# An eight-batch conditioned transformer block: order of VectorE's work in a unit, middle batches written out, order of the maxima and of the DMA queue

## What was changed

On VectorE a unit begins with the jobs and the low half `e_lo` of the unit before, then the head's sums (`norm`), the first maximum, layer norm and weight pieces, and the other maxima. On SyncE, GpSimd, ScalarE and TensorE as well as VectorE the middle batches are written out with Python's range in place of the hardware loop. TensorE makes the job M behind the merging of a head and the first score tile of its unit. SyncE's order of stores, loads and chunk writes differs, and in the last batch the weight pieces stand in other units.

```diff
--- before.py
+++ after.py
@@ -168,7 +168,7 @@
 TILES = {kind: score_tiles(kind) for kind in JOBS}
 SCORES_WITH_V = 3
 W1_PIECES = [(4, 0), (4, 1)] + [(k, half) for k in range(NK - 1) for half in range(2)]
-PIECE_UNITS = (6, 9, 11, 12, 15, 16, 19, 21, 25, 27)
+PIECE_UNITS = (6, 9, 11, 12, 19, 20, 22, 23, 30, 31)
 N_W1 = len(W1_PIECES)
 PIECE_CHUNKS = (1, 5, 9, 13)
 LN_FIRST = {2: (0,), 3: (1,), 4: (2,), 5: (3,)}, {6: (0, 1), 7: (2, 3)}
@@ -625,47 +625,48 @@
                 load_w1_tail(0)
             neg_rows(b, 1)
             load_stack(b, 2, 1, b * UN)
+            if kind != "first":
+                store_res(b - 1, 0)
             if kind == "last":
                 load_w1_tail(1)
                 load_w1(0)
-            if kind != "first":
-                store_res(b - 1, 0)
+                load_x(b, xr_in)
                 load_res(b - 1, 2)
-                store_res(b - 1, 1)
             if kind == "mid":
                 if ln:
                     load_next(b + 2)
+                load_res(b - 1, 2)
                 write_chunk(b + 1, 0)
             load_stack(b, 3, 0, b * UN + 8)
             if kind == "first":
                 load_next(b + 2)
+            else:
+                store_res(b - 1, 1)
+            if kind == "mid":
+                write_chunk(b + 1, 1)
+            neg_rows(b, 2)
+            if kind == "first":
                 write_chunk(b + 1, 0)
+            load_stack(b, 3, 1, b * UN + 8)
+            if kind == "first":
+                write_chunk(b + 1, 1)
             else:
                 load_res(b - 1, 3)
+                store_res(b - 1, 2)
             if kind == "last":
                 load_w1(1)
-                load_x(b, xr_in)
-            elif kind != "first":
-                write_chunk(b + 1, 1)
-            neg_rows(b, 2)
-            if kind != "first":
-                store_res(b - 1, 2)
-            else:
-                write_chunk(b + 1, 1)
-            load_stack(b, 3, 1, b * UN + 8)
-            if kind == "last":
                 load_w1(2)
                 store_res(b - 1, 3)
-                load_w1(3)
                 neg_rows(b, 3)
                 sp.wait_ge(yb_done, b * 2 * NT + 1)
                 load_m2(b)
                 sp.wait_ge(sct_full, b * UN + 24 + 1)
                 load_x1(0)
+                load_w1(3)
             else:
                 write_chunk(b + 1, 2)
+                write_chunk(b + 1, 3)
                 load_stack(b + 1, 0, 0, b * UN + 16)
-                write_chunk(b + 1, 3)
                 if kind != "first":
                     store_res(b - 1, 3)
                 neg_rows(b, 3)
@@ -679,7 +680,7 @@
                 load_stack(b + 1, 1, 1, b * UN + 24)
 
         body(0, "first")
-        with sp.Fori(1, B - 2) as b:
+        for b in range(1, B - 2):
             body(b, "mid")
         body(B - 2, "mid", ln=False)
         body(B - 1, "last")
@@ -836,7 +837,7 @@
                     add_output(b, t, xt[:, t, :])
 
         body(0, "first")
-        with pool.Fori(1, B - 2) as b:
+        for b in range(1, B - 2):
             body(b, "mid")
         body(B - 2, "mid", ln=False)
         body(B - 1, "last")
@@ -1025,7 +1026,7 @@
                     piece_high(N_W1)
 
         body(0, "first")
-        with act.Fori(1, B - 1) as b:
+        for b in range(1, B - 1):
             body(b, "mid")
         body(B - 1, "last")
         act.wait_ge(at_hi_done, 2 * NT)
@@ -1254,6 +1255,13 @@
             dve.tensor_tensor(z_lo[:, k, :], g_f[:, k % 2, :], f32(z_hi[:, k, :]), ALU.subtract
                               ).then_inc(sems_b["z_done"], 1)
 
+        def low_half(n, parity):
+
+            dve.wait_ge(ehi_done, n + 1)
+            cols = slice(0, T if parity else 2 * T)
+            dve.tensor_tensor(e_lo[:, parity, cols], e_f[:, parity, cols], f32(e_hi[:, parity, cols]),
+                              ALU.subtract).then_inc(elo_done, 1)
+
         def body(b, kind, ln=True):
             uses = body_uses(b, kind)
             for unit in range(UN):
@@ -1266,18 +1274,7 @@
                         if tile == N_SCORE - 1:
                             split_maxima(b * NQ + q + 1, q % NQ)
 
-                maximum(tiles[:1])
-                if unit in (0, 2) and kind != "first":
-                    norm(b - 1, H - 2 + unit // 2)
-                if unit % 2 == 0 and unit >= 4:
-                    norm(b, unit // 2 - 2)
-                maximum(tiles[1:2])
-
-                dve.wait_ge(ehi_done, n + 1)
-                cols = slice(0, T if unit % 2 else 2 * T)
-                dve.tensor_tensor(e_lo[:, unit % 2, cols], e_f[:, unit % 2, cols], f32(e_hi[:, unit % 2, cols]),
-                                  ALU.subtract).then_inc(elo_done, 1)
-                for job in JOBS[kind][unit]:
+                for job in JOBS[kind].get(unit - 1, ()):
                     if job[0] == "P":
                         chunk_low(b + job[1], job[1], job[2], uses)
                     elif job[0] == "V":
@@ -1288,7 +1285,13 @@
                         turned_low((b - 1) * len(X_ORDER) + X_ORDER.index(job), job, uses)
                     elif job[0] == "Y":
                         times_m2(b - 1, job, uses)
-                maximum(tiles[2:])
+                if unit > 0 or kind != "first":
+                    low_half(n - 1, (unit - 1) % 2)
+                if unit in (0, 2) and kind != "first":
+                    norm(b - 1, H - 2 + unit // 2)
+                if unit % 2 == 0 and unit >= 4:
+                    norm(b, unit // 2 - 2)
+                maximum(tiles[:1])
                 for batch, (first, then) in (((1, LN_FIRST),) if kind == "first" else ()) + (
                         ((b + 2, LN_NEXT),) if kind != "last" and ln else ()):
                     for t in first.get(unit, ()):
@@ -1301,10 +1304,12 @@
 
                     for t in {26: (0, 1), 27: (2, 3)}.get(unit, ()):
                         moments_b(0, t)
-                    for t in {29: (0, 1), 30: (2, 3)}.get(unit, ()):
+                    for t in {28: (0, 1), 29: (2, 3)}.get(unit, ()):
                         normalise_b(0, t)
+                maximum(tiles[1:])
             if kind != "last":
                 return
+            low_half(b * UN + UN - 1, 1)
             norm(b, H - 2)
             for k in range(NK):
                 z_low(0, k)
@@ -1326,7 +1331,7 @@
                     transposed_low(t + 2)
 
         body(0, "first")
-        with dve.Fori(1, B - 2) as b:
+        for b in range(1, B - 2):
             body(b, "mid")
         body(B - 2, "mid", ln=False)
         body(B - 1, "last")
@@ -1627,14 +1632,14 @@
 
                 if unit > 0:
                     some_scores(TILES[kind][unit - 1][2:])
-                for job in JOBS[kind][unit]:
-                    if job[0] == "M":
-                        maxima(job, b * NQ + job[1] + 1, uses)
                 if unit in (0, 2) and kind != "first":
                     merge_head(b - 1, H - 2 + unit // 2)
                 if unit % 2 == 0 and unit >= 4:
                     merge_head(b, unit // 2 - 2)
                 some_scores(tiles[:1])
+                for job in JOBS[kind][unit]:
+                    if job[0] == "M":
+                        maxima(job, b * NQ + job[1] + 1, uses)
                 for job in JOBS[kind][unit]:
                     if job[0] == "P":
                         project(b + job[1], job[1], job[2], uses, 1 if job in EARLY[kind] else None)
@@ -1691,7 +1696,7 @@
                     transpose_attn(t + 2)
 
         body(0, "first")
-        with pe.Fori(1, B - 1) as b:
+        for b in range(1, B - 1):
             body(b, "mid")
         body(B - 1, "last")
         pe.wait_ge(mm_full, len(PROLOGUE) + N_FIRST + N_MID * (B - 2) + len(in_order(JOBS["last"])))
```

## The computation

```python
def layer_norm(x):                       # over the 576 features, eps 1e-6
    mu = mean(x); var = mean((x - mu)**2)
    return (x - mu) * rsqrt(var + EPS)

mods = silu(c) @ ada_w + ada_b           # six vectors m0..m5 of 576 per batch
y = layer_norm(x) * (1 + m1) + m0
q, k, v = split(y @ qkv_w + qkv_b)       # 16 heads of 36
attn = softmax(q @ k.T / sqrt(36)) @ v   # 512 tokens
x = x + m2 * (attn @ out_w + out_b)
y = layer_norm(x) * (1 + m4) + m3
y = gelu_tanh(y @ w1 + b1)               # 576 -> 2304
x = x + m5 * (y @ w2 + b2)               # 2304 -> 576
return x                                 # (8, 512, 576) float32
```

## Baseline

| | us |
|---|---|
| median of 3 runs | 2298.87 |
| lowest and highest | 2297.52, 2300.8 |
| the profiled execution | 2298.93 |
| its span | 2297.1 |
| TensorE busy | 2114.6 (92%) |
| VectorE busy | 1133.7 (49%) |
| ScalarE busy | 1031.0 (45%) |
| GpSimd busy | 444.6 (19%) |

### Profiler output for the unedited kernel

The page is one execution under the profiler, slowest core; times in us unless marked ns, Lnnn a source line. Parts: engine busy times, 40 slices in busy tenths (PEclk is TensorE's granted clock), DMA queues, the critical chain, the costliest instruction groups (busy, mean ns, idle before and its releaser), DMA issues. The chain is left out here.

```text
span 2297.1 us, 33641 instructions
## 1 busy us (share of the span) xinstructions
PE 2114.6 (92%) x11676; PEld 1741.1 (76%) x11676; DVE 1133.7 (49%) x1955; ACT 1031.0 (45%) x1329; POOL 444.6 (19%) x411
## 2 busy tenths in 40 slices
PE   5887989899998998999997699999999999999998
PEld 2455767676776777777775489898989898989897
DVE  3376767767767677677787622222222222222211
ACT  2155666656756666566666522323232323232321
POOL 0012323232233222322334301010101010101010
PEclk8999999999999999999999799999999999999999
DMA  8423433233233332342344230202020202010000
GB/s 255 153 73 102 129 92 119 93 118 119 87 115 106 119 101 89 120 125 81 119 138 137 76 119 1 73 1 72 0 72 0 72 0 72 0 53 19 27 25 21
DMA packets 118135, 189.17 MB, mean 82 GB/s; under 512 B 33450, under 2 KB 33450, under 8 KB 117468
## 3 DMA queue, kind: packets, MB, share of 16 engines
q1 hardware_dynamic: 117988, 187.30, 26.1%
HBM read 129.99 MB, written 56.74 MB: 81 GB/s over the span
## 5 line engine op out<-in xcount | busy, mean ns | idle before, releaser
L1104 DVE TENSOR_REDUCE rowneg<-scs 128x1 f32<-128x512 f32 x512 | 346.9, 684 | 302.1 <-PE scs L1487 300.5
L1342 DVE TENSOR_TENSOR h_lo<-g_f,h_hi 128x512 fp32r<-128x512 f32 x144 | 104.6, 726 | 695.3 <-ACT h_hi L1045 695.3
L1042 ACT ACTIVATE g_f<-mm,b_sb 128x512 f32<-128x512 f32 x144 | 99.1, 688 | 677.1 <-PE mm L1416 677.0
L988 ACT ACTIVATE e_f<-sct 128x1024 f32<-128x1024 f32 x256 | 260.7, 1018 | 154.9 <-PE sct L1624 154.9
L799 POOL TENSOR_TENSOR e_lo<-e_f,e_hi 128x512 fp32r<-128x512 f32 x128 | 168.7, 1318 | 749.2 <-ACT e_hi L996 749.2
L1416 PE MATMUL mm<-z_hi,w_hi 128*128 128x512 f32 x720 | 285.3, 396 | 3.7 <-DVE z_lo L1254 3.1
L1416 PE MATMUL mm<-z_lo,w_hi 128*128 128x512 f32 x720 | 284.5, 395 | 0.0
L1725 PE MATMUL pv<-w_piece,h_hi 128*128 128x256 f32 x1024 | 280.7, 282 | 0.9 <-DVE h_lo L1342 0.9
L996 ACT ACTIVATE e_hi<-e_f 128x1024 fp32r<-128x1024 f32 x256 | 270.8, 1058 | 7.2
L1278 DVE TENSOR_TENSOR e_lo<-e_f,e_hi 128x1024 fp32r<-128x1024 f32 (+1 forms) x256 | 269.8, 1054 | 4.4 <-ACT e_hi L996 4.3
L1487 PE MATMUL scs<-ks,qs 108*128 108x512 f32 x512 | 219.3, 435 | 35.0 <-DMA ks<-qk_scr 25.1
(11 more groups left out here) (173 smaller groups left out, 4341.4 us busy)
## 6 DMA issues: line engine op xcount, KB each, us to landing
qk_scr<-dense SPq DMA_DIRECT2D x72, 512.0 KB, 3.0
qs<-qk_scr SPq DMA_DIRECT2D x192, 144.0 KB
ks<-qk_scr SPq DMA_DIRECT2D x192, 144.0 KB
xt<-in_x SPq DMA_DIRECT2D x36, 288.0 KB, 4.0
raw_w<-in_w SPq DMA_DIRECT2D x8, 1152.0 KB, 7.4
xn<-x SPq DMA_DIRECT2D x32, 288.0 KB, 6.4
xr<-x SPq DMA_DIRECT2D x32, 288.0 KB, 5.7
out_x<-xr SPq DMA_DIRECT2D x32, 288.0 KB, 2.1
```

What stands on the lines that cost most here:

```text
L988: act.activation(e_f[:, unit % 2, :].rearrange("p (k t) -> p k t", k=2), sct[:, :, :], ACT.Exp, scale=SCALE).then_inc(sct_free, 1)
L1104: dve.tensor_reduce(rowneg[:, t, q * HQ + i:q * HQ + i + 1], scs[:, tile % 2, :], AX_X, ALU.max, negate=True).then_inc(scs_free, 1)
L1342: dve.tensor_tensor(h_lo[:, j % 2, :], g_f[:, j % 2, :], f32(h_hi[:, j % 2, :]), ALU.subtract).then_inc(s["h_done"], 1)
```

## Timing with the edit

The edit saved 3.4% of the run time.

| | before | after |
|---|---|---|
| median, us | 2299.84 | 2221.14 |
| lowest and highest, us | 2297.52, 2301.24 | 2219.66, 2225.14 |
| ratio (95% interval) | | 0.9662 (0.9645 to 0.9678) |
| span of the profiled execution, us | 2297.1 | 2220.3 |

The change takes 3.4% off, about 78 us; the forecast was 2266 us, with 2250 as the lower end of its range.

The account below looks back on a forecast made before the run. The prediction took TensorE, busy about 92% of each 140 us stretch, to bound the attention batches. Terms of -25, -7, -5, -3, +4 and +3 sum to -33 us, giving 2266 us, range 2250 to 2281.

Parts of the forecast that it names:

- The jump: TensorE's loop of six middle batches, first score matmul: written-out batches lose five issue waits, -17.5 and -8, together -25 us.
- its one issue wait: First batch, already written out: just one issue wait, at its end, so straight code was expected to be fetched in time.
- the clock: Behind each of five waits at a batch's start, low granted clock loses about 1.6 us of work: -8 us.
- The alternative that the waits are the fetching of code as such, and stay when written out: Five waits stay or spread, while e_lo behind jobs stalls short units: about 2308 us; chance of slower 0.04.
- The small waits behind jobs: Waits inside batches: -5 us before the output product, -7 before the transposes, -3 on ks, against +4 and +3.
- the low halves: VectorE makes jobs' low halves before e_lo: of 8.1 + 4.2 + 3.9 us before the output product, -5 us.
- the maxima: Turning the maxima behind a score tile covers part of 9.7 + 9.0 us of waits before the transposes: -7 us.
- 7 us given back: Losses set against the gains: +4 us for later e_lo behind a job, +3 us in the last batch.
- The DMA order: New order of DMA transfers may save some of the 14.4 us of waits on ks: -3 us.
- The wait for `e_lo`: e_lo comes later behind a job, so the wait for it, 1.2 us before, should grow by 4 us.
- The last batch: Weight pieces sit in units 30 and 31, and the last e_lo stands behind the last piece: +3 us.

## Looking back

### Why the forecast of a gain was right and its size wrong

The forecast was 33 us less, to 2266 us; the kernel became 78 us faster, 2221.14 us at a ratio of 0.9662 (0.9645 to 0.9678). **The main cause of the measured gain is two parts of about equal size, both in the middle batches: the loop's jump, and the orders on VectorE and in the DMA queue, which gain most only together.** Cut at the first score matmul of batches 1 and 6, the five batches take 748.3 us before and 679.9 after. With the middle batches written out and nothing else changed they take 712.4 us (35.9 less); with the orders alone 710.1 us (38.2 less). On top of the written-out batches the new order of transfers with the maxima's new place gives 9.8 us (702.6), VectorE's new order with the maxima's new place nothing (715.2), and all of them 32.5.

- **The jump: right in kind, too small.** The forecast read five waits of 17.5 us put down to issue as the loop's jump, and added 8 us for the low clock behind them, 25 us in all. With the middle batches written out and nothing else changed, the kernel lost all five waits, and the run as a whole went down by 1.76% (1.47 to 2.05), some 40 us. The trace shows the fetch at work: instruction packets of 16 KB bunch at 562, 566 and 570 us around a jump, and after the change they come evenly. The Trainium skill, Runtime: NRT & Kernel Launch, section "Instruction fetch mechanics", says that a taken branch whose target is not in the engine's small instruction memory must wait for a fetch of it, while straight code is fetched ahead. The traces here agree, with 3.0 to 4.2 us of TensorE's idle time at each jump and no issue wait in the written-out middle batches. The forecast expected that from the first batch, which was written out before, and read its one issue wait as standing at its end. It stands at its start, a wait of 1.8 us for the first score matmul, and it is there in every kernel run here, written out or not. So the sign was misread, though what was expected of it came true; what that wait is stays open.
- **The term that was mis-sized there is the clock.** It was priced at 1.6 us a jump, 8 us in all, from 4 us at 0.59 of the clock. The trace has 35.9 us at half clock (1.2 GHz) in the five batches, in stretches of 3.4 or 6.8 us at each jump and one of 3.4 us in the middle of four of the batches. With the batches written out alone there is none, though the small waits in the batch stayed. TensorE's busy time for the same matmuls fell by 15.2 us, 3 us a jump, in place of the 8 us in all. The forecast looked at one boundary for 8 us and did not add up the clock record over a batch.
- **The alternative that the waits are the fetching of code as such, and stay when written out:** ruled out by the same run; one of the two queues that bring instructions (q8) carried 65 packets in place of 81.
- **The small waits behind jobs: the step that failed most.** The forecast took 5 of 16 us of waits for the low halves, 7 for the maxima, and 3 of 14 for ks, less 7 us given back: 8 us net. The orders gave 38.2 us alone and 32.5 on top of the written-out batches. Of the 45 us of TensorE's idle time in the five batches that is not the jump's, 19 are left. In the changed kernel VectorE's order is worth 22.7 us (702.6 us with it put back), where the forecast took 5. The maxima's place is worth 6.2 us (686.1 us with it put back, waits for `neg_pair` 10.4 in place of 4.1), close to the 7 of the forecast.
- **The DMA order was taken for a side matter.** The forecast took 3 us for it; put back alone, it costs 35.3 us (715.2). One store moved back in the queue costs 32.5 (712.4): the store waits for GpSimd's sum, and layer norm's loads and the stack of the last quarter can only be issued behind it, so that TensorE waits up to 4.1 us for the stack and then runs at half clock. The forecast priced the queue by the waits of the trace before, 13 us in the five batches. But these are what is left when TensorE is slow: with the other waits gone, and the old queue kept, TensorE comes to the same score tile 5.7 us sooner (63.3 us into the batch, not 69.0), but the stack is issued only 2.5 us sooner. That is why VectorE's new order is worth 22.7 us with the new queue, while with the old one it and the maxima's new place gain nothing (715.2 us with them, 712.4 without).
- **The wait for `e_lo`.** Said to grow by 4 us in the middle batches; it did not (0.8 us in five batches, before and after).
- **The last batch: right sum by luck, wrong parts.** Said to take 3 us more; it takes 2.6 more (131.7 against 129.1 us), and the same code of it took 134.6 us in another run. But with VectorE's order put back in the changed kernel it takes 120.4 us: the new order costs 11.3 us there, since `e_lo` and the later maxima stand behind a weight piece or a layer norm step. TensorE waits 14.0 us for `e_lo` in place of 6.2 and 7.9 us for the maxima (`rowneg`) in place of 2.3. The rest of the change had won 8.7 us. The trace before has waits of 5.1 us for ks and 3.3 us for `qs` there that are gone, which points to the queue's order in the last batch, but that was not run by itself.
- **Where 9.4 us of busy time went.** With the batches written out alone and after the whole change, the clock is full in the five batches, and yet the same matmuls are busy for 670.2 and 660.8 us. Matmuls of 0.40 us start 0.23 us apart when nothing holds them, so the first 0.16 us or so of every wait counts as busy. The lists of waits have 70 in the one and 27 in the other, so by this estimate the 43 fewer hold some 7 of the 9.4 us; the rest, waits too short for the list, is not shown.

### What to carry to other kernels

A wait that the profile puts down to issue at the first instruction of a loop's body can be the price of the jump: here 7.2 us each with the clock behind it, which writing the loop out gave back. When several waits of the bounding engine are removed together, ask which load's arrival it will meet next, and measure that load's slack from the start of the iteration: the waits in the old trace tell only what is missing at the old pace. In a queue that issues in order, keep a store that waits for computed data behind the loads that are already due. The Trainium skill, Perfetto Trace Analysis, section "DMA Optimizations", says that it may make sense to give inputs and outputs different issuing engines, above all with loops or control flow; no run here tried it.

### What the runs showed of the hardware

- A jump of the loop costs TensorE 3.0 to 4.2 us of idle time and some 3 us by the clock. Stretches at half clock in the middle of four batches, 72 to 91 us behind the jump, went with it too. The waits for ks right ahead of them were 1.1 to 2.2 us with the loop and at most 1.5 us without; whether that is the reason stays open.
- A wait of 2.8 to 4.1 us for ks within a batch (the old DMA order, or one store) went with 3.4 or 6.8 us at half clock. Waits of 1.1 us are not told apart so simply: the one at a batch's end is followed by none in any middle batch of the changed kernel, but by 3.4 us at half clock in four of the five batches where one store was moved back (from 543.8 and 687.1 us, among others).
- Written out, the kernel fetches fewer instruction packets than in a loop (q8 65 against 81, q14 40 against 66), and the packets of the loop bunch at its jumps.
